# Sparse expert layers with one region of rows per expert, a packed block register on SyncE, and the dispatch buffers cleared in another layer

**Trace summary.** The page is one execution under the profiler, slowest core; times in us unless marked ns, Lnnn a source line. Parts: engine busy times, 40 slices in busy tenths (PEclk is TensorE's granted clock), DMA queues, the critical chain, the costliest instruction groups (busy, mean ns, idle before and its releaser), DMA issues. The chain is left out here.

```text
span 3763.7 us, 77407 instructions
## 1 busy us (share of the span) xinstructions
PE 2870.1 (76%) x20969; PEld 2101.9 (56%) x20969; DVE 2418.0 (64%) x8183; ACT 2045.7 (54%) x4794; POOL 1098.7 (29%) x1397
## 2 busy tenths in 40 slices
PE   5888888554757658888897588829788888887784
PEld 3555555332446536666665478725555555566684
DVE  5888888846364448888878522243588788788422
ACT  4666666402411148888886244413688787753121
POOL 2222222002044321111110550341544454510614
PEclk8667767555869958778775699969687777768897
DMA  6000000000037500000000487716333333354564
GB/s 247 1 0 0 0 0 0 1 0 1 0 98 201 163 27 2 1 1 0 0 1 1 147 227 200 212 35 281 94 88 89 95 89 90 94 102 87 172 181 130
DMA packets 368862, 297.01 MB, mean 79 GB/s; under 512 B 163046, under 2 KB 314956, under 8 KB 367588
## 3 DMA queue, kind: packets, MB, share of 16 engines
q1 hardware_dynamic: 354276, 264.85, 24.6%
q0 software_dynamic: 14336, 29.39, 2.6%
HBM read 168.55 MB, written 125.57 MB: 78 GB/s over the span
## 5 line engine op out<-in xcount | busy, mean ns | idle before, releaser
L509 ACT ACTIVATE scratch<-scratch 128x256 f32<-128x256 f32 x1536 | 696.0, 502 | 346.3 <-POOL scratch L698 165.0
L417 PE MATMUL bank<-ident,scratch 128*128 128x128 f32 x3072 | 668.5, 356 | 99.1 <-DVE scratch L582 78.8
L417 PEld LDWEIGHTS bank<-ident,scratch 128*128 128x128 f32 x3072 | 431.9, 177 | 336.3 <-issue 195.4
L582 DVE SCALAR_TENSOR_TENSOR scratch<-bank,scratch 128x512 f16<-128x512 f32 x768 | 524.4, 683 | 58.2 <-ACT scratch L517 36.1
L406 PE MATMUL bank<-keep 48*128 48x256 bf16 x1536 | 370.7, 332 | 24.0 <-DVE scratch L1175 10.7
L464 PE MATMUL bank<-scratch,select 128*128 128x256 bf16 x2304 | 378.5, 311 | 7.1 <-POOL scratch L349 7.1
L436 PEld LDWEIGHTS bank<-scratch 128*128 128x128 f16 x6144 | 297.7, 105 | 116.7 <-DVE scratch L588 77.7
L436 PE MATMUL bank<-scratch 128*128 128x27 bf16 (+1 forms) x6144 | 290.8, 180 | 67.3 <-DVE scratch L588 64.1
L2011 POOL DMA_INDIRECT scratch<-answers,scratch x224 | 212.1, 947 | 419.1 <-DMA answers<-scratch 257.0
L1806 PE MATMUL bank<-scratch,arena 128*128 128x128 f32 x2464 | 333.6, 279 | 0.0
L517 ACT ACTIVATE scratch<-bank 128x512 f16<-128x512 f32 x512 | 300.7, 587 | 58.5 <-PE bank L417 57.2
(11 more groups left out here) (249 smaller groups left out, 4714.3 us busy)
## 6 DMA issues: line engine op xcount, KB each, us to landing
arena<-in_experts SPq DMA_DIRECT2D x176, 256.0 KB
numerators<-scratch SPq DMA_DIRECT2D x256, 168.0 KB
arena<-in_experts SPq DMA_DIRECT2D x132, 322.0 KB
relative_keys<-scratch SPq DMA_DIRECT2D x32, 832.0 KB, 3.5
scratch<-dispatched SPq DMA_DIRECT2D x308, 64.0 KB
answers<-scratch SPq DMA_DIRECT2D x308, 64.0 KB
arena<-relative_keys SPq DMA_DIRECT2D x128, 144.0 KB
scratch<-numerators SPq DMA_DIRECT2D x32, 312.0 KB, 3.6
```

Source lines behind the costliest of these rows:

```text
L417: ins = pe.transpose(self.b_tr[u % 2][:, (e * QT + kt) * P:(e * QT + kt + 1) * P], self.p[:, u % P_RING, e, self.pad + kt * P:self.pad + ( ...
L509: ins = act.activation(self.p[:, u % P_RING, e, self.numbers], self.s[:, u % S_RING, e, :], ACT.Exp, bias=self.ext[:, u % S_RING, e:e + 1] ...
L582: dve.scalar_tensor_tensor(self.pT[:, slot, 1, :], self.b_tr[u % 2][:, :], NUMERATOR_SCALE, self.pT[:, slot, 0, :], ALU.mult, ALU.subtract ...
```

**Starting point.**

| what | before |
|---|---|
| median of 3 runs | 3771.53 us (3767.41 to 3785.15) |
| profiled execution: time | 3765.45 us |
| profiled execution: span | 3763.7 us |
| TensorE matmul busy | 2870.1 us (76%) |
| VectorE busy | 2418.0 us (64%) |
| ScalarE busy | 2045.7 us (54%) |
| GpSimd busy | 1098.7 us (29%) |
| mean DMA rate | 79 GB/s |

**Task.**

```python
x = x + _L0_attn_ref(_layernorm(x), ...)
x = x + _L0_ffn_ref(_layernorm(x), ...)      # fake-quantized 128 x 128 product
x = x + _L1_attn_ref(_layernorm(x), ...)     # state space and gated MLP
x = x + _L1_ffn_ref(_layernorm(x), ...)      # 8 experts, top 2
x = x + _L2_attn_ref(_layernorm(x), ...)
x = x + _L2_ffn_ref(_layernorm(x), ...)      # 12 experts, top 3
x = x + _L3_attn_ref(_layernorm(x), ...)
x = x + _L3_ffn_ref(_layernorm(x), ...)      # 8 experts, top 2

def _L1_ffn_ref(x, Wr, Wg, Wu, Wd):
    logits = xt @ Wr
    vals, idx = jax.lax.top_k(logits, TOP_K)
    vals = jax.nn.softmax(vals, axis=-1)
    comb = (one_hot(idx, N_EXPERTS) * vals[..., None]).sum(axis=1)
    gate = jax.nn.silu(jnp.einsum('td,edh->eth', xt, Wg))
    up = jnp.einsum('td,edh->eth', xt, Wu)
    expert_out = jnp.einsum('eth,ehd->etd', gate * up, Wd)
    return jnp.einsum('etd,te->td', expert_out, comb)
```

**Change tried.** The parts become 8, 8 and 16 tiles. Every expert gets a fixed region of 32 blocks of rows in both buffers, and its tokens go on behind each other over all parts. Parts 0 and 1 only process blocks that are full; the last part processes what is left, padded once. There are 71 blocks in layers 1 and 3 (9 + 16 + 46) and 107 in layer 2 (13 + 24 + 70). Unused block numbers go to spare blocks behind the regions. VectorE computes for every block its expert and its block of rows, packed into one integer, which SyncE loads into a register and takes apart with a division and a remainder. Gathers are in groups that end at tile 16, 24, 28 and 32, each when its blocks are stored, and VectorE's adds are laid out at one per 0.6 blocks from 4 blocks after that. The buffers grow from 132 to 454 blocks of 64 KB each. They are zeroed by 12 DMAs, issued in the network of layer 0 instead of at the start.

```diff
-SPANS = (8, 16, 8)
+SPANS = (8, 8, 16)
-def blocks_of(experts, top):
-    return [tiles * top + experts for tiles in SPANS]
+REGION = TOKENS // P
+REGION_LOG2 = 5
+GATHERED = (16, 24, 28, 32)
+GATHER_LAG, GATHER_PACE = 4, 0.6
+def full_blocks(tiles, experts, top):
+    return tiles * top - (experts - 1)
+def begun_blocks(tiles, experts, top):
+    return tiles * top + experts - 1
+def parts_of(experts, top):
+    ends = [full_blocks(FIRST_TILE[h] + SPANS[h], experts, top) for h in range(len(SPANS) - 1)]
+    ends.append(begun_blocks(TILES, experts, top))
+    return [end - start for start, end in zip([0] + ends, ends)]
+def used_blocks(experts, top):
+    return REGION * experts + parts_of(experts, top)[-1]
...
-                return pe.value_load(owner_i[0:1, h, b:b + 1], min_val=0, max_val=E - 1)
+                return pe.value_load(expert_i[b:b + 1, h:h + 1], min_val=0, max_val=E - 1)
...
-                link(dve.tensor_copy(flat(before[0][:, PADS:PADS + HT, :]), b_counts[h][:, 256:256 + HT * E]))
-                for n in range(4):
-                    s, frm, to = 1 << n, before[n % 2], before[1 - n % 2]
-                    link(dve.tensor_tensor(to[:, PADS:PADS + HT, :], frm[:, PADS:PADS + HT, :],
-                                           frm[:, PADS - s:PADS + HT - s, :], ALU.add))
...
+                link(dve.tensor_tensor_scan(cum[:, 0:E * HT], goes_on[h][:, 0:E * HT], b_counts[h][:, 256:256 + HT * E], 0.0,
+                                            ALU.mult, ALU.add))
+                link(dve.tensor_tensor(rank_, b_counts[h][:, 0:HT * E], cum[:, 0:E * HT], ALU.add))
...
+                link(dve.tensor_copy(expert_f[:, h:h + 1], expert_i[:, h:h + 1]))
+                dve.scalar_tensor_tensor(both_i[:, h:h + 1], expert_f[:, h:h + 1], float(used), slot_f[:, h:h + 1],
+                                         ALU.mult, ALU.add).then_inc(owner_ready, 1)
...
+            combined_at, at = [], 0.0
+            for _, _, end_, _ in answers:
+                at = max(at + GATHER_PACE, end_ + GATHER_LAG)
+                combined_at.append(at)
...
-                if h and n >= first_block[h] + 6 and answers[done][0] < h:
+                while done < len(answers) and combined_at[done] <= n:
                     combine(done)
                     done += 1
...
-                ex = sp.value_load(owner_i[0:1, h, b:b + 1], min_val=0, max_val=E - 1)
+                both[n] = sp.value_load(both_i[b:b + 1, h:h + 1], min_val=0, max_val=E * used - 1)
+                ex = both[n] // used
                 sp.dma_start(wring[:, slot, :], package[ds(ex, 1)].rearrange("e p c -> (e p) c")).then_inc(w_full[slot], 16)
+            def rows_at(buffer, n):
+                at = both[n] % used
+                return by_block(buffer)[ds(at, 1)].rearrange("n p d -> (n p) d")
...
-                sp.dma_start(xb[:, n % XB_RING, :], xd[n * P:(n + 1) * P, :]).then_inc(xb_full[n % XB_RING], 16)
+                sp.dma_start(xb[:, n % XB_RING, :], rows_at(xd, n)).then_inc(xb_full[n % XB_RING], 16)
...
-                sp.dma_start(yd[n * P:(n + 1) * P, :], y[:, n % Y_RING, :]).then_inc(y_stored[n % Y_RING], 16)
+                sp.dma_start(rows_at(yd, n), y[:, n % Y_RING, :]).then_inc(y_stored[n % Y_RING], 16)
...
+        def clear_dispatch(sp):
             sp.wait_ge(zeros_set, 1)
             for part in dispatch_parts:
                 sp.dma_start(part, areas["arena2"][:, 0:part.shape[1]]).then_inc(zeros_stored, 16)
...
-            layer0_mlp(nc, m, w, ready["f0"], keep)
+            layer0_mlp(nc, m, w, ready["f0"], keep, clear_dispatch)
```

More of the change, by code:

```diff
@@ L1343, with layer0_mlp @@
 QUANTIZE_LINKS = 11
-def layer0_mlp(nc, m, w, weights_ready, keep):
+def layer0_mlp(nc, m, w, weights_ready, keep, beside):
     name = "f0"
@@ L1365, in layer0_mlp, with _ @@
     with nc.Block() as block:
+        @block.sync
+        def _(sp):
+            beside(sp)
         @block.scalar
@@ L1706, in sparse_experts @@
     E, K, HT = experts, top, WIDEST
-    NBs = blocks_of(experts, top)
-    NB, blocks = max(NBs), sum(NBs)
+    NBs = parts_of(experts, top)
+    blocks = sum(NBs)
+    used = used_blocks(E, K)
+    assert max(NBs) <= P and REGION == 1 << REGION_LOG2
+    LISTS = len(GATHERED)
     first_block = [sum(NBs[:h]) for h in range(len(SPANS))]
@@ L1721, in sparse_experts @@
     total = m.carve(HT)
-    hot = m.carve(K, HT, E)
-    mask = m.carve(len(SPANS), HT, E)
+    hot = m.carve(K * E * HT)
+    mask = m.carve(len(SPANS), E * HT)
     weight = m.carve(TILES, K)
[L1725 to L1729, removed]
+    goes_on = [m.carve(E * HT) for _ in range(len(SPANS))]
+    cum = m.carve(E * HT)
+    rank = m.carve(E * HT)
+    picked = m.carve(K * E * HT)
+    base, carry, done_blocks = m.carve(E), m.carve(E), m.carve(E)
+    regions, ones_ = m.carve(E), m.carve(LISTS * E)
+    counts = m.carve(LISTS, E)
+    counts_i = m.carve(LISTS * E).bitcast(I32)
+    bound = m.carve(1 + LISTS, E)
+    amount, end, start, offset = (m.carve(LISTS * E) for _ in range(4))
+    begun, ended, taken = (m.carve(LISTS * E) for _ in range(3))
+    slot_f = m.carve(len(SPANS))
     place_f = m.carve(HT, K)
     place_u = m.carve(TILES, K).bitcast(U32)
[L1732 to L1735, removed]
+    slot_i = m.carve(len(SPANS)).bitcast(I32)
+    expert_i = m.carve(len(SPANS)).bitcast(I32)
+    expert_f = m.carve(len(SPANS))
+    both_i = m.carve(len(SPANS)).bitcast(I32)
     wring = area[:, 0:W_RING * columns].rearrange("p (s c) -> p s c", c=columns)
@@ L1762, in sparse_experts @@
     flat = lambda a: a.rearrange("p a b -> p (a b)")
-    answers = [(h, k, t) for h in range(len(SPANS)) for k in range(K) for t in range(SPANS[h])]
+    by_block = lambda a: a.rearrange("(n p) d -> n p d", p=P)
+    gathers = [(a, b, begun_blocks(b, E, K)) for a, b in zip((0,) + GATHERED, GATHERED)]
+    answers = [(T, k, end_, b - a) for a, b, end_ in gathers for k in range(K) for T in range(a, b)]
     part_of = lambda n: max(h for h in range(len(SPANS)) if first_block[h] <= n)
@@ L1779, in _ @@
                 pe.wait_ge(mask_ready, h + 1)
-                pe.matmul(b_counts[h][:, 0:HT * E], w["earlier"][:, :], flat(mask[:, h, 0:HT, :]), start=True, stop=True)
-                pe.matmul(b_counts[h][:, 256:256 + HT * E], w["every"][:, :], flat(mask[:, h, 0:HT, :]),
+                pe.matmul(b_counts[h][:, 0:HT * E], w["not_earlier"][:, :], mask[:, h, 0:HT * E], start=True, stop=True)
+                pe.matmul(b_counts[h][:, 256:256 + HT * E], w["every"][:, :], mask[:, h, 0:HT * E],
                           start=True, stop=True).then_inc(counts_full, 1)
@@ L1868, in link @@
                 dve.wait_ge(chain, links)
[L1870 to L1873, removed]
+            ins = dve.memset(ones_, 1.0)
+            for h, HT in enumerate(SPANS):
+                ins = dve.memset(goes_on[h][:, 0:E * HT], 1.0)
             link(ins)
-            link(dve.tensor_scalar(first_slot, w["iota"][:, 0:NB], float(P), None, ALU.mult))
+            for h, HT in enumerate(SPANS):
+                dve.memset(goes_on[h][:, 0:E * HT].rearrange("p (e t) -> p e t", t=HT)[:, :, 0:1], 0.0)
+            dve.memset(carry, 0.0)
+            dve.memset(done_blocks, 0.0)
+            dve.tensor_scalar(regions, iota, float(REGION), -float(REGION * E), ALU.mult, ALU.add)
+            link(dve.tensor_scalar(base, iota, float(REGION * P), None, ALU.mult))
             def route(h):
-                HT, NB = SPANS[h], NBs[h]
+                HT = SPANS[h]
                 tiles = slice(FIRST_TILE[h], FIRST_TILE[h] + HT)
[L1880 to L1884, removed]
+                best_, where_, wheref_, shifted_, e_ = (best[:, 0:HT, :], where[:, 0:HT, :], wheref[:, 0:HT, :],
+                                                        shifted[:, 0:HT, :], e[:, 0:HT, :])
+                hot_ = hot[:, 0:K * E * HT].rearrange("p (k e t) -> p k e t", k=K, t=HT)
+                hot_ke = hot[:, 0:K * E * HT].rearrange("p (k n) -> p k n", k=K)
+                picked_ke = picked[:, 0:K * E * HT].rearrange("p (k n) -> p k n", k=K)
+                by_expert = lambda a: a[:, 0:E * HT].rearrange("p (e t) -> p e t", t=HT)
+                total_, rank_, place_ = total[:, 0:HT], rank[:, 0:E * HT], place_f[:, 0:HT, :]
+                mask_ = mask[:, h, 0:E * HT]
                 dve.wait_ge(logits_ready, h + 1)
@@ L1897, in route @@
                 for k in range(K):
-                    ins = dve.tensor_tensor(hot_[:, k, :, :], iota.unsqueeze(1).broadcast_to([P, HT, E]),
-                                            wheref_[:, :, k:k + 1].broadcast_to([P, HT, E]), ALU.is_equal)
+                    ins = dve.tensor_tensor(hot_[:, k, :, :], iota.unsqueeze(2).broadcast_to([P, E, HT]),
+                                            wheref_[:, :, k:k + 1].rearrange("p t k -> p k t").broadcast_to([P, E, HT]), ALU.is_equal)
                 link(ins)
                 if K == 3:
```

(99 more changed lines are left out.)

7 lines of the change are left out of this document (2 added, 5 removed).

**Estimate beforehand.** Time was taken as blocks times pace plus tails, with TensorE nearly full in layer 3. From 3771 us, less 128 (blocks) and 42 (tails), plus 21 (routing, boundary waits) and 4 (interference): 3626 us, between 3585 and 3675 us.

**Effect.** Change in run time: -4.2%.

The kernel after the change takes 3615.18 us (median of 4 runs, 3609.75 to 3617.39), against 3770.36 us before on the same chip. The ratio is 0.9579, with a 95% interval of 0.9551 to 0.9606. The forecast was 3626 us, between 3585 and 3675 us.

What follows compares the result with a forecast made beforehand.

Steps and rivals of the forecast that it cites:

- Blocks: Expert layers: removing 17, 25 and 17 blocks at their old pace saves 139 us, counted as 128 us.
- scatters and gathers crowding into fewer blocks: Expert layers' blocks: scatters and gathers keep their bytes in fewer blocks, so 128 us are counted instead of 139.
- new waits at the boundaries of the parts: Expert layers: waits for scatters at the earlier part boundaries add 4 us per layer.
- SyncE's longer register work: Each block of the expert layers: SyncE's register work was expected to fit in the gaps of a block.
- Tails behind the last block: After each expert layer's last block: fewer gathers left at 1.25 us each, 50 us less, counted as 42.
- the unexplained discount: Tails of the expert layers: 50 us less worked out from the gathers left, but only 42 us counted.
- Routing: Before each expert layer's first block: a longer chain of small VectorE operations adds about 3 us per layer.
- Clearing: Beside a network that needs no DMA: clearing 60 MB takes 140 us and ends well before layer 1's experts.
- the forecast's 4 us for interference: Clearing of the buffers beside the network: 4 us allowed for interference.
- The step that missed: Blocks of the expert layers: TensorE nearly full in layer 3, SyncE's register work fitting in the gaps of a block.
- The prediction's rival: Expert layers' blocks: SyncE's division, remainder and address arithmetic limit every block, 3.2 us each, kernel near 3825 us; slower 0.04.

**Why the prediction was right, and where a step of it missed.**

The forecast was 3626 us (3585 to 3675 us) and the kernel takes 3615 us, ratio 0.9579. The main cause of the gain is the smaller number of blocks. The three expert layers go over 71, 107 and 71 blocks of 128 rows instead of 88, 132 and 88, and their blocks take 608 instead of 726 us, 118 of the 149 us of the traced difference. With 59 unneeded blocks put back and all else as after the change, the kernel took 3736 us and the blocks 743 us.

- **Blocks.** The forecast was 139 us for 59 blocks at their old pace, less 11 us for scatters and gathers crowding into fewer blocks and 12 us for new waits at the boundaries of the parts: 116 us net. The traces show 118 us net, but not for these reasons, so that part of the match is luck. Taking the 59 blocks away is worth 135 us (743 against 608 us), so little is lost by crowding and waits; SyncE's weight issues are never more than 3.8 us apart from a layer's sixth on. The other 17.5 us are what the same 308 blocks take longer after the change (743.3 against 725.8 us). The forecast put the most likely cause of these, SyncE's longer register work, at nothing: its pass through a block takes 0.11 us more. That this is the cause is argued and not shown by a run of its own.
- **Tails behind the last block.** The forecast worked out 50 us less, from gathers left times 1.25 us, and counted 42 without saying why; measured were 43.8 us (105.5 to 61.7 us). The mechanism is right: 80 gathers start behind the last down products before and 45 after, and 35 x 1.25 is 43.8 us. It had expected 78 and 38, so the unexplained discount covered a miscount. With the adds spread over one block each instead of 0.6, 102 gathers were left, the three tails grew again to 133 us and the kernel took 3681 us. So the closer adds are worth some 66 us by themselves in the new schedule, and the tail is the gathers that GpSimd could not start before the last block, each 1.25 us.
- **Routing.** A longer chain of small VectorE operations was to cost 3 us per layer. From the router's first product to the first block it takes 129.5 us before and 129.2 us after: nothing.
- **Clearing.** Moved beside layer 0's network, 60 MB are cleared at 424 to 437 GB/s and cost nothing that the trace shows: VectorE leaves that network at 849.8 us, and left it at 850.0 us before. At the start of the program the same clearing took 35 us, since 12 issues hold SyncE for 41 us and all engines wait for it there (the first preparation ends at 71.9 instead of 34.6 us). The move therefore pays for the larger buffers, which the fixed regions need; the forecast's 4 us for interference were not used. The rate is near the 435 GB/s that the Trainium skill, "DMA: Bandwidth & Descriptors", section "Where 436 GB/s comes from", works out for the port fabric, and above the 358 GB/s that it names as the side that binds for transfers between DRAM and on-chip memory; here the measurement decides.
- **Not forecast.** The stretches between the expert layers became 13.3 us longer. 7.5 us of that are layer 1's state space, 30.6 instead of 23.1 us, at a granted clock of 0.50 (1.2 GHz) where it had reached 0.84 in a 10 us stretch before. It is not the clearing's doing: with the clearing at the start of the program it took 30.6 us too, and with the extra blocks, whose clearing stands where the change put it, 24.1 us. Of the seven kernels with the change it stayed at 0.50 in five and rose in two. What decides it is open; such a stretch is worth 7 us either way, in kernels whose code for it is the same.

**The step that missed** is what bounds a block. The prediction said that TensorE is nearly full there, and that SyncE's register work would fit in the gaps of a block. SyncE, which issues a block's three DMAs, sets the pace wherever its issues are short. The distance of its weight issues while the blocks run, as lower quartile / median in us:

| kernel | layer 1 | layer 2 | layer 3 |
|---|---|---|---|
| before | 2.06 / 2.07 | 2.08 / 2.33 | 2.06 / 2.14 |
| after | 2.18 / 2.19 | 2.18 / 2.39 | 2.17 / 2.19 |
| two register loads | 2.66 / 2.67 | 2.66 / 2.68 | 2.66 / 2.67 |
| no register load | 1.79 / 2.09 | 1.92 / 2.31 | 1.89 / 1.90 |
| a quarter of the first product's weights | 2.18 / 2.19 | 2.18 / 2.19 | 2.16 / 2.17 |

With a register load the floor is the same in all three layers, though TensorE needs about 1.6 us for a block of layer 1 and 1.9 us for one of the others. With two register loads instead of the packed one it rose to 2.65 us and the kernel took 3711 us, 96 us longer, 90 us of them in the blocks. With no register load, every block taking fixed weights and rows, it became 1.90 us in layer 3, TensorE's own pace, and the kernel took 3571 us. With a quarter of the first product's weights, at half of the bytes, it stayed at 2.17 us, and the kernel took 3589 us. For the kernel before, the limit is read from its timeline (the same 2.06 us in all layers) and no run tried it. The total came out right because the number of blocks multiplies all of it, TensorE's, SyncE's and the transfers' work alike. The prediction's rival, SyncE's arithmetic at 3.2 us per block, was the right kind of danger: division and remainder are cheap (0.08 us per block together), but the load of a value into a register is not (0.5 us). Packing expert and place into one value is what kept the fixed regions from giving back 96 us.

The profile hid it. TensorE's waits there are put down to the DMA of rows ("scratch<-dispatched", 44.6 us in layer 1 before, 41.7 us after), but that DMA was late because it was issued late: over the three layers the wait is 117 us after, 204 us with two register loads and 76 us with none, on rows of the same size. The Trainium skill, "DMA: Bandwidth & Descriptors", section "Anatomy of one DMA — SWDGE (gpsimd) path", says that DMA engines don't wait on semaphores and that every such wait happens on the issuing sequencer before dispatch. By that rule, all loads of a block stand in line behind SyncE's waits, register loads and issues, and the equal distances of its issues agree.

What stays open: the mean of a block without register loads is 2.15 to 2.34 us and not 1.90, and with a quarter of the weights 2.27 to 2.36 us. In both, single issues last 1 us and more instead of 0.33 to 0.44. Whether scatters and gathers that share the DMA engines make them so was not tried, nor was moving the stores or the weights to another issuing engine.

**What to carry to other kernels.**

When work goes in padded pieces, count the pieces: padding each expert once, instead of once per part, took away 19% of the blocks and 16% of their time here. Look at the distance between the DMA issues of the queue that feeds a loop: if it is constant and longer than the compute engine's work, suspect the issuing engine, even where the profile names a DMA as the releaser, and test it by giving that engine one load more or less per pass. There, loading one packed value and taking it apart is cheaper than two loads, and a large clearing belongs beside a stretch in which nobody waits for the issuing engine.

**What the runs showed of the hardware.**

- One more load of a value from on-chip memory into a register of SyncE lengthened its pass through a block by 0.48 us (2.65 against 2.17 us), though a division and a remainder of 0.08 us fell away with it. Its own row in the trace is only 0.27 us, with 0.15 us of register operations behind it. None of it counts as busy in the profile.
- A DMA of 5 MB from SyncE is not always issued in 0.4 us: the last ones of 12 took up to 10.6 us each, and held SyncE while the earlier ones moved at 427 GB/s.
- A DMA with an address from a register issues no slower than one with a fixed address: 0.33 us against 0.43 us for the load of rows. The register work ahead of it, 0.10 us, takes the gain back.
